# Seven gathered steps become 896 single-row loads issued by SyncE, with the row address in a register

### What is the reference?

```python
theta_x = (x[dst] - x[src]) @ theta_w.T + theta_b
phi_x = x[src] @ phi_w.T + phi_b
e = relu(theta_x + phi_x)                       # 100000 x 256
out = segment_max(e, dst, num_segments=6250)    # an empty segment gives 0
y = layernorm(x + where(isfinite(out), out, 0)) # over the 256 features, no scale
```

### What was edited?

The first steps of groups 35, 69, 99, 130, 162, 194 and 226 leave the list of gathered steps, so that GpSimd issues 696 gathers. Their 7 x 128 rows are loaded by SyncE, one row (1 KB) in a DMA of its own, four after the store of each group from group 0 to group 223. Before every sixteenth row, sixteen row numbers are loaded into SyncE registers from a small tile in SBUF. The rows of a step collect in one of three slots of a new tile `direct`; VectorE waits for all 128 before it folds the step. To make room, `bias2`, `ones` and `diag` now lie in `far`, and `none` in `fix`; GpSimd's last wait for the empty row stands earlier.

```diff
+DIRECT = 7
+DIRECT_SLOTS = 3
+ROWS_A_GROUP = 4
+LOADED = 16
+DIRECT_GROUPS = (35, 69, 99, 130, 162, 194, 226)
...
+    DIRECT_OF = {START[g]: m for m, g in enumerate(DIRECT_GROUPS)}
...
-    GATHERED = [k for k in range(STEPS) if k not in EARLY_OF and k not in PRODUCT_OF]
+    GATHERED = [k for k in range(STEPS) if k not in EARLY_OF and k not in PRODUCT_OF and k not in DIRECT_OF]
...
+        direct = sb("direct", [P, DIRECT_SLOTS, D])
...
-        bias2 = sb("bias2", [P, D])
+        bias2 = far[:, 0, :]
+        ones = far[:, 1, 0:P]
+        diag = far[:, 1, P:2 * P]
...
+        idx_direct = sb("idx_direct", [DIRECT * P // LOADED, LOADED], I32)
...
+        none = fix
...
+            sp.dma_start(idx_direct[:], src_direct).then_inc(s_rownums, 16)
+            sp.wait_ge(s_rownums, 16)
             sp.wait_ge(s_none, 1)
...
+            def load_row(i):
+                m, p = divmod(i, P)
+                if p == 0 and m >= DIRECT_SLOTS:
+                    sp.wait_ge(s_fold, DIRECT_STEPS[m - DIRECT_SLOTS] + 1)
+                if p % LOADED == 0:
+                    held["rows"] = nc.values_load_multi_w_load_instructions(
+                        idx_direct[i // LOADED:i // LOADED + 1, :], engines=[mybir.EngineType.SP], min_val=0, max_val=N - 1,
+                        skip_runtime_bounds_check_because="src holds row numbers of x")[1]
+                sp.dma_start(direct[p:p + 1, m % DIRECT_SLOTS, :],
+                             b_table[bass.ds(held["rows"][p % LOADED], 1), :]).then_inc(s_direct[m], 16)
...
                 sp.dma_start(to, hist[:, slot:slot + n, :]).then_inc(s_hout[g % HELD], 16)
+                for i in range(ROWS_A_GROUP * g, min(ROWS_A_GROUP * (g + 1), DIRECT * P)):
+                    load_row(i)
...
+                if k in DIRECT_OF:
+                    return direct[:, DIRECT_OF[k] % DIRECT_SLOTS, :]
...
+                if START[g] in DIRECT_OF:
+                    dve.wait_ge(s_direct[DIRECT_OF[START[g]]], 16 * P)
```

More of the change, by code:

```diff
@@ L25, with build @@
 HOT = 6
+DIRECT = 7
[3 more added lines that the diff above has]
+DIRECT_GROUPS = (35, 69, 99, 130, 162, 194, 226)
 PRODUCT_SPANS = ((27, 61, 6), (61, 95, 6), (95, 123, 6), (123, 151, 6), (151, 179, 6), (179, 205, 6), (205, 231, 5))
-def build(nc, x, xt, src_first, src, src_t, dst, theta_t, phi_t, theta_b, phi_b, out):
+def build(nc, x, xt, src_first, src_direct, src, src_t, dst, theta_t, phi_t, theta_b, phi_b, out):
     N, D = x.shape
@@ L67, in build @@
             PRODUCT_OF[START[g]] = (b, j)
+    DIRECT_OF = {START[g]: m for m, g in enumerate(DIRECT_GROUPS)}
+    DIRECT_STEPS = list(DIRECT_OF)
+    assert all(k not in EARLY_OF and k not in PRODUCT_OF for k in DIRECT_STEPS) and DIRECT_STEPS[-1] < START[NG - 8]
+    assert all(ROWS_A_GROUP * (g - 2) >= P * (m + 1) for m, g in enumerate(DIRECT_GROUPS)) and P % LOADED == 0
     SPLIT_BY = PAIRS + 2
@@ L146, in build @@
         bias = sb("bias", [P, D])
-        bias2 = sb("bias2", [P, D])
+        bias2 = far[:, 0, :]
+        ones = far[:, 1, 0:P]
+        diag = far[:, 1, P:2 * P]
+        assert D == 2 * P
         early = sb("early", [P, max(EARLY, NT), D])
@@ L153, in build @@
         idx = sb("idx", [P, STEPS], I32)
+        idx_direct = sb("idx_direct", [DIRECT * P // LOADED, LOADED], I32)
         idx_first = sb("idx_first", [P, EARLY], I32)
         reset = sb("reset", [P, STEPS])
-        none = sb("none", [P, D])
         hi = sb("hi", [P, STEPS], BF16)
@@ L180, in build @@
         ident = sb("ident", [P, P])
-        ones = sb("ones", [P, P])
         small = sb("small", [P, 16])
         fix_row = sb("fix_row", [P, 1], I32)
-        diag = sb("diag", [P, P])
         carry_on = sb("carry_on", [P, P])
@@ L220, in build @@
         s_first = sem("first_src_loaded")
+        s_rownums = sem("row_numbers_loaded")
         s_idx = sem("src_loaded")
@@ L240, in build @@
         s_got_end = sem("last_row_gathered")
+        s_direct = [sem(f"rows_loaded_one_by_one{m}") for m in range(DIRECT)]
         s_fold = sem("steps_folded")
@@ L338, in load_pair @@
                 sp.dma_start(b_pair[:, i % 2, 0:n], pairs[:, 2 * i:2 * i + n]).then_inc(s_pair[i % 2], 16)
+            held = {}
+            def load_row(i):
[8 more added lines that the diff above has]
+                             b_table[bass.ds(held["rows"][p % LOADED], 1), :]).then_inc(s_direct[m], 16)
             sp.wait_ge(s_bout[0], 16 * (CHUNKS + 1) // 2)
@@ L411, in _ @@
                     ).then_inc(s_got[g % LANDED] if k < STEPS - 1 else s_got_end, 16)
+            pool.wait_ge(s_noneout, 16)
             for i in range(HELD):
@@ L419, in _ @@
             pool.wait_ge(s_ends, 1)
-            pool.wait_ge(s_noneout, 16)
             for i in range(HELD):
@@ L443, in _ @@
             act.dma_start(bias[:], theta_b.rearrange("(a d) -> a d", a=1).broadcast_to([P, D])).then_inc(s_bias, 16)
-            act.dma_start(bias2[:], phi_b.rearrange("(a d) -> a d", a=1).broadcast_to([P, D])).then_inc(s_bias, 16)
+            act.dma_start(bias2, phi_b.rearrange("(a d) -> a d", a=1).broadcast_to([P, D])).then_inc(s_bias, 16)
             for t in range(NT):
@@ L559, in _ @@
             pe.wait_ge(s_const, 1)
-            pe.matmul(ps_b[:, 0, 0:P], ones[:], diag[:], start=True, stop=True).then_inc(s_flags, 1)
+            pe.matmul(ps_b[:, 0, 0:P], ones, diag, start=True, stop=True).then_inc(s_flags, 1)
             pe.wait_ge(s_const, 2)
@@ L671, in _ @@
             nc.vector.memset(edges[:, 0:1], 0.0)
-            nc.vector.memset(ones[:], 1.0)
-            nc.vector.memset(fix[:], -FLT_MAX)
+            nc.vector.memset(ones, 1.0)
             nc.vector.memset(late_max[:], -FLT_MAX)
@@ L714, in _ @@
             nc.vector.tensor_copy(lo[:], pos.bitcast(I32))
-            then(nc.vector.tensor_scalar(diag[:], ident[:], small[:, 1:2], None, ALU.mult))
+            then(nc.vector.tensor_scalar(diag, ident[:], small[:, 1:2], None, ALU.mult))
             dve.wait_ge(s_bias, 32)
-            nc.vector.tensor_tensor(bias[:], bias[:], bias2[:], ALU.add).then_inc(s_const, 1)
+            nc.vector.tensor_tensor(bias[:], bias[:], bias2, ALU.add).then_inc(s_const, 1)
             dve.wait_ge(s_const, 1)
@@ L895, in _ @@
             scales(len(TAIL) - 1, deviations(len(TAIL) - 1))
-_INS = ["x", "xt", "src_first", "src", "src_t", "dst", "theta_t", "phi_t", "theta_b", "phi_b"]
+_INS = ["x", "xt", "src_first", "src_direct", "src", "src_t", "dst", "theta_t", "phi_t", "theta_b", "phi_b"]
 def kernel(x, src, dst, L0_gnn_theta_w, L0_gnn_theta_b, L0_gnn_phi_w, L0_gnn_phi_b):
@@ L923 @@
         "src_t": by_p.reshape(P, steps).T,
-        "src_first": by_p.reshape(P, steps)[:, [GROUP * g for g in EARLY_GROUPS]], "dst": windows,
+        "src_first": by_p.reshape(P, steps)[:, [GROUP * g for g in EARLY_GROUPS]],
+        "src_direct": by_p.reshape(P, steps).T[[GROUP * g for g in DIRECT_GROUPS]].reshape(-1, LOADED), "dst": windows,
         "theta_t": np.asarray(L0_gnn_theta_w).T, "phi_t": np.asarray(L0_gnn_phi_w).T,
```

### What does the profiler show before the change?

The page is one execution under the profiler, slowest core; times in us unless marked ns, Lnnn a source line. Parts: engine busy times, 40 slices in busy tenths (PEclk is TensorE's granted clock), DMA queues, the critical chain, the costliest instruction groups (busy, mean ns, idle before and its releaser), DMA issues.

```text
span 1301.0 us, 11163 instructions
## 1 busy us (share of the span) xinstructions
PE 781.3 (60%) x3067; PEld 396.1 (30%) x3067; DVE 643.2 (49%) x1563; ACT 326.0 (25%) x708; POOL 780.3 (60%) x812
## 2 busy tenths in 40 slices
PE   4273323658775888886578467749765885664000
PEld 3162112334443444332233222223322332443000
DVE  4002547636464555644354444446553543557658
ACT  1033335422242323211221121113112111110336
POOL 7704766756665666566566656566665665663671
PEclk9576555779887898888788779779897886877555
DMA  6465768646564566565656556556565565864344
GB/s 220 138 223 195 231 177 268 226 153 202 183 212 147 198 199 208 190 216 183 193 186 207 189 179 220 159 182 225 175 206 182 174 200 174 288 228 164 109 142 156
DMA packets 120775, 250.69 MB, mean 193 GB/s; under 512 B 19349, under 2 KB 61290, under 8 KB 120714
## 3 DMA queue, kind: packets, MB, share of 16 engines
q1 hardware_dynamic: 81498, 143.40, 30.3%
q0 software_dynamic: 38640, 105.53, 28.9%
q10 hardware_dynamic: 576, 1.06, 0.3%
HBM read 134.50 MB, written 115.45 MB: 192 GB/s over the span
## 4 chain that ended last, share of the span: by engine, by line
PE 38%; another core or an unknown queue 24%; issue 16%; DVE 10%; ACT 5%; DMA 4%; POOL 2%; SPq 0%; DVEq 0%; ACTq 0%; POOLq 0%
PE ps_a L602 27%; PE ps_a L626 3%; PE ps_b L578 2%; DVE acc L751 2%; DMA work<-b_table 2%; ACT hist L480 2%; POOL rows L433 1%; DVE work L784 1%; DVE hist L751 1%; POOL rows L408 1%; PE acc L554 1%; PE ps_a L554 1%; DVE shared L874 1%; DVE stats L888 1%
## 5 line engine op out<-in xcount | busy, mean ns | idle before, releaser
L408 POOL DMA_INDIRECT rows<-b_table,idx x703 | 677.7, 964 | 436.4 <-issue 193.6
L602 PE MATMUL ps_a<-work,shared 128*128 128x512 bf16 x2058 | 526.3, 408 | 103.1 <-issue 64.2
L602 PEld LDWEIGHTS ps_a<-work,shared 128*128 128x128 bf16 x2058 | 207.6, 103 | 390.7 <-issue 162.8
L480 ACT COPY hist<-acc 128x512 f32<-128x512 f32 x253 | 146.3, 594 | 407.9 <-DVE hist L751 228.6
L784 DVE TENSOR_SCALAR work<-short_sources,node 128x512 bf16<-128x512 int16 x343 | 121.0, 382 | 248.4 <-PE ps_a L602 134.8
L578 PE MATMUL ps_b<-diff_sb,conv_t 128*128 128x256 f32 x204 | 79.1, 526 | 150.8 <-ACT conv_t L472 106.2
L751 DVE SCALAR_TENSOR_TENSOR acc<-hist,reset,rows 128x256 f32<-128x256 f32 x173 | 84.3, 487 | 154.8 <-ACT hist L480 132.5
L751 DVE SCALAR_TENSOR_TENSOR hist<-acc,reset,rows 128x256 f32<-128x256 f32 x253 | 122.3, 483 | 27.4 <-issue 1.8
L751 DVE SCALAR_TENSOR_TENSOR acc<-acc,reset,rows 128x256 f32<-128x256 f32 x253 | 124.6, 493 | 16.3 <-DVE acc L751 1.4
L578 PEld LDWEIGHTS ps_b<-diff_sb,conv_t 128*128 128x128 f32 x204 | 48.6, 257 | 171.2 <-ACT conv_t L472 114.3
L626 PE MATMUL ps_a<-theta_sb,shared 128*128 128x256 f32 x196 | 62.9, 475 | 37.0 <-issue 30.4
(11 more groups left out here) (138 smaller groups left out, 542.2 us busy)
## 6 DMA issues: line engine op xcount, KB each, us to landing
runmax<-hist SPq DMA_DIRECT2D x260, 384.0 KB
rows<-b_table,idx POOLq DMA_INDIRECT x703
b_table<-rows SPq DMA_DIRECT2D x7, 896.0 KB, 6.1
shared<-in_xt SPq DMA_DIRECT2D x49, 128.0 KB
work<-b_table SPq DMA_DIRECT2D x24, 256.0 KB
early<-in_x SPq DMA_DIRECT2D x12, 512.0 KB
out<-hist SPq DMA_DIRECT2D x11, 512.0 KB, 2.9
shared<-in_xt SPq DMA_DIRECT2D x7, 512.0 KB
```

The lines of the kernel that those rows point to most:

```text
L408: pool.indirect_dma_start(out=rows[:, PLACE[k], :], out_offset=None, in_=b_table, in_offset=bass.IndirectOffsetOnAxis(ap=idx[:, k:k + 1], ...
L480: nc.scalar.copy(hist[:, slot:slot + n - 1, :], acc[:, at:at + n - 1, :]).then_inc(s_copied, 1)
L602: mm = pe.matmul(ps_a[k][:].rearrange("p j d -> p (j d)"), split[:, part, t, k * P:(k + 1) * P], hot[:, i % HOT, :], start=(t == 0 and par ...
```

### What were the times without the change?

| | before |
|---|---|
| median of 3 runs | 1298.41 us (1297.03 to 1307.87) |
| time of the profiled execution | 1303.46 us |
| its span | 1301.0 us |
| PE busy | 781.3 us (60%) |
| DVE busy | 643.2 us (49%) |
| ACT busy | 326.0 us (25%) |
| POOL busy | 780.3 us (60%) |
| DMA queue q1 (hardware) | 81498 packets, 143.40 MB, 30.3% of 16 engines |
| DMA queue q0 (software) | 38640 packets, 105.53 MB, 28.9% of 16 engines |

### What was expected?

The prediction took GpSimd's gathers to bound some 80% of the stretch from about 170 to 1160 us. It summed 1298.4 - 7 + 1 = 1292.4 us and forecast 1292.5 us, range 1284 to 1305 us.

### Faster or slower?

New time over old: 1.065, so slower.

The changed kernel took 1384.29 us in the median (1382.56 to 1396.29, ten runs) and the kernel before, on the same chip, 1302.96 us (1295.44 to 1309.34). The ratio is 1.065, 95% interval 1.061 to 1.068: slower by 6.5%, far outside the forecast range of 1284 to 1305 us. The ratio is taken over the fast runs of both kernels and can differ by a few tenths of a per cent from the quotient of the two medians, here 1.062. The profiled execution took 1391.19 us, with a span of 1389.4 us.

The account below looks back on a forecast made before the run.

Parts of the forecast that it names:

- Gathers bound the fold for 80% of the time, so seven fewer gain 7 us: From 170 to 1160 us GpSimd's gathers, 1.25 us each, set the fold's pace for 80%; seven fewer gain 0.8 x 8.75 = 7 us.
- Four rows take 1.3 us, with the register loads under 2 us in a group of 4.3 us, and SyncE keeps up: On SyncE's queue, four rows at 0.33 us each plus register loads take under 2 us of each 4.3 us group; no loss.
- Six groups of buffers stand behind the stores: At SyncE's stores of the groups, six groups of buffers were to stand behind them; no time of its own was given.
- The strongest way to the other side: On SyncE a register-addressed row takes about 1 us, four fill the group, seven folds lose 2 to 3 us each: about 1310 us.
- Small rows cost the DMA engines 1 us: In the DMA engines, the small single-row transfers cost a little, for which 1 us was taken off the gain.

### Why was the prediction wrong?

In the kernel before GpSimd gathers the rows of the seven steps; each other kernel below loads them by SyncE in another way. Beside each stand the time that SyncE still waited for ScalarE's copies between 170 and 1150 us of its trace, and the ratio of its time to that of the kernel before:

| SyncE's work for the seven steps | waiting, us | ratio |
|---|---|---|
| none (kernel before) | 562 | 1 |
| 7 DMAs of 128 rows | 565 | 0.991 (0.987 to 0.995) |
| 896 row DMAs, constant addresses | 294 | 1.004 (1.001 to 1.008) |
| 448 row DMAs, register addresses, 28 register loads | 216 | 1.005 (1.001 to 1.009) |
| 896 row DMAs, constant addresses but for 56, 56 register loads | 207 | 1.005 (1.001 to 1.009) |
| 2688 plain instructions, 7 DMAs | 97 | 1.011 (1.004 to 1.017) |
| the change: 896 row DMAs, 1792 register instructions, 56 loads | 14 | 1.065 (1.061 to 1.068) |

(The 207 us are from an execution some 10 us longer than the median of its kernel.)

**The main cause.** SyncE ran out of time. It fetches the rows and also issues the store of every group, in one order. The row work came to some 896 us in all, and between 170 and 1150 us it waited for copies for 14 us alone, where it had waited 562 us before. It became the pace of the whole fold: stores went out late, so that VectorE waited 160.2 us and ScalarE 100.8 us for buffers that were still being written out, and the rows came late, 62.7 us more for VectorE. The median rose from 1302.96 to 1384.29 us. With constant addresses, the same 896 DMAs on the same queue measured 1.004. With half of the rows it was 1.005, so the greater part of the loss is no price per row but sets in when SyncE's spare time is gone. Nor do single prices add up to it: over the seven large DMAs, 896 row DMAs with constant addresses cost 1.4% and 2688 plain instructions 2.0%, 3.4% together, and the change 7.5%. Of the runs in this table only the change has VectorE or ScalarE waiting for a store. How much of the 81 us is due to the late stores and how much to the late rows was not separated; no run put the stores on another queue and left the rows where they were.

**Gathers bound the fold for 80% of the time, so seven fewer gain 7 us: the size about right, the reason not borne out.** In the kernel before, from 170 to 1160 us, VectorE waited 134.8 us for TensorE, 133.3 us for ScalarE's copies and 113.4 us for work that the profile does not name, and never for a gathered row, which was asked for 8.5 us or more before its fold. GpSimd had 2% of the chain that ended last, TensorE 38%. That GpSimd was busy for most of the stretch did not make it the pace. With the seven steps loaded by seven large DMAs the ratio was 0.991, about 12 us gained (7 to 17 us by its interval), so the 7 us fit by luck. By which wait this gain comes was not shown.

**Four rows take 1.3 us, with the register loads under 2 us in a group of 4.3 us, and SyncE keeps up: the step that failed.** It had three gaps. The price was taken from a store with a constant address, 0.33 us; a row with its address in a register is three instructions and 0.42 us. The register loads are 1.85 us each, one in four groups, near the forecast. The Trainium skill, page "Runtime: NRT & Kernel Launch", section "Instruction fetch mechanics", gives about 200 ns a register for a TENSOR_LOAD, even for many registers at once; here a TENSOR_LOAD of 16 values from SBUF took 1.85 us, 0.12 us each, and the measurement decides. These two alone would have been 480 us, 2.1 us in each of 224 groups, and by this count would have fitted. The third gap is the one that counted: in stretches each SyncE instruction takes 0.70 us or a multiple, however small, so the rows cost 896 us, 4.0 us a group. With a store and now and then another load on top, that is the whole of a group: 4.1 us before (239 stores from 170 to 1160 us; the forecast had 4.3 us), and 4.5 us in the changed kernel (261 stores from 118 to 1290 us).

**Six groups of buffers stand behind the stores: no help.** Buffers bridge a delay. They do not help a queue that falls behind again in each of 224 groups.

**The strongest way to the other side: named, but too small.** It was that a row takes 1 us and uses up the group, at 1310 us. The rows did take 1.0 us each in the mean, with their register loads (896 us for 896). But the price was put on seven late steps, at 2 to 3 us each (14 to 21 us on 1298 is 1312 to 1319 us rather than 1310), while late stores made VectorE wait 56 times and ScalarE 27 times, all through the fold.

**Small rows cost the DMA engines 1 us: a term with no row behind it, and too low, though the remainder is small.** Replacing seven large DMAs by 896 single ones with constant addresses cost 1.4% with SyncE far from full, about 18 us. 2688 plain instructions without those DMAs cost 2.0%. So this part, too, seems to come with load on SyncE rather than with the transfers. By which wait it comes was not separated; ScalarE's wait for the loads of table tiles early in the kernel, which SyncE issues too, is one candidate: 41.2 us before, 42.3 us with the seven large DMAs, 56.4 us with constant addresses, 74.0 us with the plain instructions and 86.1 us with the change.

**What stays open.** Why SyncE's instructions are stretched was not shown. They go with long rows of gathers (the last section); the run that was to test this, with the look-ahead of the gathers cut from 18 to 9, left those rows as frequent as they were, and so tells nothing of it (its ratio was 1.059, with 7 us of waiting). Each time here is of an execution that the profiler recorded, so no run tells whether the recording has a part in the stretches. And the runs with constant addresses load rows 0 to 127 of the table: that the change's rows lie elsewhere was tested only with half of them.

### What carries over to other kernels?

Before work is moved to a queue that looks idle, count its instructions, not its DMAs: a row fetched by a register address was three instructions, and the price of one is not that of the best line, since in the changed kernel more than half of SyncE's time passed in stretches where each took 0.70 us or more (543 us of 980). Look then at what else stands in that queue in order; here each group's store stood behind four rows, and the whole fold behind the stores. The Trainium skill, page "Trainium Kernel Development and Optimization", section "Key Constraints", says that issuing DMAs from several engines saves only the sequencer's issue time. No run here issued the rows from several engines; what the runs show is that issue time can be what is missing, since the same bytes in seven DMAs measured 0.991 and in 896 with register addresses 1.065. And an engine that is busy most of the time need not be the pace: before work is taken off it, look whether anyone waits for it; here VectorE did not wait once for a gathered row from 170 to 1160 us.

### What did the runs show of the hardware that was not expected?

SyncE and TensorE have stretches in which each instruction, a register operation, a DMA or a semaphore increment of SyncE, a weight load or a matmul of TensorE, takes 0.70 us or a multiple. Both show it at once in the timeline of the changed kernel, near 576 us:

```profile
571.26 7.79 SPq L366 DMA_DIRECT2D direct<-b_table  x4
...
574.63 0.95 POOL L439 DMA_INDIRECT rows<-b_table,idx  x1 [0.30 <-issue]
575.55 0.38 PE L633 MATMUL ps_a<-work,shared 128*128 128x512 bf16 x1 [1.25 <-issue]
575.88 0.94 POOL L439 DMA_INDIRECT rows<-b_table,idx  x1 [0.30 <-issue]
576.26 0.10 PEld L633 LDWEIGHTS ps_a<-work,shared 128*128 128x128 bf16 x1 [2.03 <-issue]
576.98 0.38 PE L633 MATMUL ps_a<-work,shared 128*128 128x512 bf16 x1 [1.05 <-issue]
577.68 0.10 PEld L633 LDWEIGHTS ps_a<-work,shared 128*128 128x128 bf16 x1 [1.33 <-issue]
```

TensorE's starts lie 0.71, 0.72 and 0.70 us apart, and the granted clock has no part in it: from 566 to 579 us it was 0.96, nearly all of the time at its upper level of 2.4 GHz. GpSimd's gathers go on at one in 1.25 us. The two engines do not enter such a stretch together: at 573.06 us, when SyncE's four rows of 7.79 us had already begun, TensorE still did five matmuls in 1.24 us. In the trace of the changed kernel, of SyncE's instructions between 170 and 1150 us, those stretched (0.6 to 2.9 us to the next start, at a multiple of 0.70 us) were 8% while GpSimd was not issuing gathers back to back, 14% in the first four gathers of a row, 59% in the fifth to ninth and 77% from the tenth on (gathers of a row start at most 1.4 us apart). With 2688 plain instructions in place of the row DMAs it was 8, 19, about 63 and 80%. This is how the two go together, and no proof of which makes which. A long row of gathers is not enough for it: in the kernel before, 2 of the 114 SyncE instructions in the fifth or a later gather of a row lasted over 0.6 us themselves, and 201 of 545 in the changed kernel. TensorE has the stretches in the kernel before too (some 80 weight loads, about 105 us); SyncE, with little more than one store a group to issue, lost almost nothing to them there.
